# Matrix inverse: second row of a double step multiplied by the pivot, quantising moved to the expert stage, output projection in split passes

### Which function is being tuned?

```python
gram = raw.T @ raw
chol = cholesky(gram + 0.0001 * eye, lower=True)
inv_chol = solve_triangular(chol, eye, lower=True)
q = raw @ inv_chol.T
signs = jnp.sign(jnp.sum(q * raw, axis=0, keepdims=True))
...
output = jnp.sum(out_per_expert * routing_mask[..., None], axis=-2)
...
out = jnp.einsum('bhst,bhtd->bhsd', attn, v)
out = out.transpose(0, 2, 1, 3).reshape(B, S, E)
out = out @ Wo.T
...
def _weight_fake_quant(w):
    scale = jnp.max(jnp.abs(w), axis=1, keepdims=True) / QMAX
    return jnp.clip(_ste_round(w / scale), -QMAX - 1.0, QMAX) * scale
```

### What was edited?

In `prepare`, VectorE forms the second row of a double step as (second row x first pivot) - (first row x the second row's first element), instead of second row - first row x (element / pivot); one instruction falls away. Its side work is cut into half pieces, at most one for each double step, placed by `piece_at`; TensorE's slots begin at step j = 6 instead of 12, `proj` has two buffers, and the loads of x no longer wait for the feed-forward weights. The tail of the inverse has fewer instructions. Row maxima, masks, rounding and clipping of the feed-forward weights move to `experts`: VectorE takes the maxima, GpSimd rounds and clips, TensorE turns 36 blocks in six groups during chunks 2 to 4, and ScalarE copies them out. In `attention`, heads and `wo` are split into high and low fp32r parts and multiplied in three passes; VectorE forms the low part of the heads, and ScalarE takes over the copy of the result.

```diff
-        proj = s.sb("proj", [P, CH])
+        proj = s.sb("proj", [P, 2, CH])
...
@@ -172,9 +152,26 @@
         for kind, n in slots:
             slot_of[kind, n] = at
             at += 1 if kind == "modulation" or (kind, n) == ("fold", 0) else TILES
-        for i in range(5):
-            slot_of["turn", i] = at + 2 * i
-        FIRST_SLOT = 12
+        LAST_SLOT = at
+        FIRST_SLOT = 6
+
+        def step_after(kind, n):
+
+            size = 1 if kind == "modulation" or (kind, n) == ("fold", 0) else TILES
+            return (slot_of[kind, n] + size - 1 + FIRST_SLOT) // 2
+
+
+        wanted = [(step_after("project", c) + 3, "low", c, h) for c in range(CHUNKS) for h in range(2)]
+        later = [(step_after("fold", i) + 2, "fold_low", i, h) for i in range(3) for h in range(2 if i else 1)]
+        later += [(step_after("modulation", 0) + 1, "modulation", i, 0) for i in range(KT)]
+        later += [(step_after("modulation", 0) + 3, "modulation", 0, 1)]
+        later += [(2 + i, "second_bias", i, 0) for i in range(3)]
+        piece_at = {}
+        for first, kind, n, part in wanted + sorted(later):
+            while first in piece_at:
+                first += 1
+            piece_at[first] = (kind, n, part)
+        assert max(piece_at) < R // 2 - 1
 
         with nc.Block() as block:
 
...
-
                         sp.dma_start(raw_t[:, :], io["raw_t"]).then_inc(ld_raw_t, 16)
-                        sp.wait_ge(ld_ffn, 16 * 7)
                     sp.dma_start(w["x"][:, :, c * CH:(c + 1) * CH], io["x"][c]).then_inc(ld_x[c], 16)
...
                 sp.wait_ge(ld_late, 16)
+                sp.wait_ge(ld_ffn, 16 * 7)
...
-                    need(act, proj_low, c)
+                    need(act, proj_low, 2 * (c - 1))
...
                 project(2)
                 fold(2)
-                shift(range(0, 6))
-                project(3)
-                shift(range(6, 2 * MT))
-                project(4)
...
+                for c in range(3, CHUNKS):
+                    project(c)
...
+                for i, name in enumerate(("wq", "wk", "wv")):
+                    split(name, i)
...
-                    occupy(nc, w, bank[6], 4 if j < FIRST_SLOT else 2)
+                    occupy(nc, w, bank[6], 2 if FIRST_SLOT <= j < FIRST_SLOT + LAST_SLOT else 5)
+                pe.wait_ge(row_used, R // 2 + 1)
...
+                def low(c, h):
                     v.wait_ge(proj_high, c + 1)
-                    part = w["hid"][R:P, c * CH:(c + 1) * CH]
-                    nc.vector.tensor_tensor(part, proj[R:P, :], part.bitcast(F32), ALU.subtract).then_inc(proj_low, 1)
-
-                def fold_low(i):
+                    half = slice(h * CH // 2, (h + 1) * CH // 2)
+                    part = w["hid"][R:P, c * CH:(c + 1) * CH][:, half]
...
+                    kind, i, part = piece_at.get(n, (None, 0, 0))
+                    if kind == "low":
+                        low(i, part)
+                    elif kind == "fold_low":
+                        if i == 0:
+                            selection()
+                        fold_low(i, part)
+                    elif kind == "modulation":
+                        modulation(i, part)
+                    elif kind == "second_bias":
+                        second_bias(i)
...
@@ -519,13 +425,13 @@
                     v.wait_ge(row_ready, j + 1)
                     me.add(nc.vector.reciprocal(col[:, 0:1], first_row[:, 0:1]))
                     v.wait_ge(row_ready, j + 2)
-                    me.add(nc.vector.tensor_copy(second[:, :], second_row))
+                    me.add(nc.vector.tensor_scalar(second[:, :], second_row, first_row[:, 0:1], None, ALU.mult))
                     me.wait(me.n - 1)
-                    me.add(nc.vector.tensor_scalar(col[:, 2:3], second_row[:, 0:1], col[:, 0:1], -1.0, ALU.mult, ALU.mult))
                     me.add(nc.vector.scalar_tensor_tensor(col[:, 1:2], elim[:, j:j + 1], col[:, 0:1],
                                                           w["below"][:, j:j + 1], ALU.mult, ALU.mult))
                     me.wait(me.n - 1)
-                    me.add(nc.vector.scalar_tensor_tensor(second[:, :], first_row, col[:, 2:3], second[:, :], ALU.mult, ALU.add))
+                    me.add(nc.vector.scalar_tensor_tensor(second[:, :], first_row, second_row[:, 0:1], second[:, :],
+                                                          ALU.mult, ALU.subtract))
                     me.wait(me.n - 1)
                     me.add(nc.vector.scalar_tensor_tensor(rows, first_row, col[:, 1:2], rows, ALU.mult, ALU.add))
                     me.wait(me.n - 1)
@@ -533,13 +439,11 @@
                     me.link(nc.vector.scalar_tensor_tensor(col[:, 1:2], elim[:, j + 1:j + 2], col[:, 0:1],
                                                            w["below"][:, j + 1:j + 2], ALU.mult, ALU.mult))
                     nc.vector.scalar_tensor_tensor(rows, second[:, :], col[:, 1:2], rows, ALU.mult, ALU.add).then_inc(row_used, 1)
-                    side(j - FIRST_SLOT)
-                    side(j - FIRST_SLOT + 1)
+                    side(j // 2)
                     v.wait_ge(row_used, j // 2 + 2)
 
-                me.link(nc.vector.tensor_tensor(scratch[:, :], elim[:, 0:R], ident[0:R, 0:R], ALU.mult))
-                nc.vector.tensor_reduce(col[:, 3:4], scratch[:, :], AX_X, ALU.add).then_inc(chol_done, 1)
-                nc.vector.sem_inc(m_copied, 1)
+                nc.vector.scalar_tensor_tensor(scratch[:, :], elim[:, 0:R], 1.0, ident[0:R, 0:R], ALU.mult, ALU.mult,
+                                               accum_out=col[:, 3:4]).then_inc(chol_done, 1)
                 v.wait_ge(m_turned, 1)
                 nc.vector.tensor_copy(inv_t[:, :], bank[0][0:R, 0:R]).then_inc(m_copied, 1)
                 v.wait_ge(root_ready, 1)
@@ -548,14 +452,13 @@
                 me.link(nc.vector.tensor_scalar(col[:, 6:7], col[:, 6:7], 0.5, None, ALU.mult))
                 me.link(nc.vector.reciprocal(col[:, 5:6], col[:, 6:7]))
                 v.wait_ge(q_ready, 1)
-                me.link(nc.vector.tensor_scalar(q_t[:, 0, :], bank[1][0:R, 0:R], col[:, 5:6], None, ALU.mult))
-
-                me.link(nc.vector.tensor_tensor(scratch[:, :], q_t[:, 0, :], raw_t[:, :], ALU.mult))
-                me.link(nc.vector.tensor_reduce(col[:, 7:8], scratch[:, :], AX_X, ALU.add))
+
+                me.link(nc.vector.scalar_tensor_tensor(scratch[:, :], bank[1][0:R, 0:R], 1.0, raw_t[:, :], ALU.mult, ALU.mult,
+                                                       accum_out=col[:, 7:8]))
                 me.link(nc.vector.tensor_scalar(col[:, 7:8], col[:, 7:8], 0.0, 2.0, ALU.is_ge, ALU.mult))
-                me.link(nc.vector.tensor_scalar(col[:, 7:8], col[:, 7:8], -1.0, None, ALU.add))
-                me.link(nc.vector.tensor_scalar(q_t[:, 1, :], q_t[:, 0, :], col[:, 7:8], None, ALU.mult))
-                nc.vector.tensor_copy(q_t[:, 0, :], q_t[:, 1, :]).then_inc(q_signed, 1)
+                me.link(nc.vector.tensor_scalar(col[:, 7:8], col[:, 7:8], -1.0, col[:, 5:6], ALU.add, ALU.mult))
+                nc.vector.tensor_scalar(q_t[:, :, :], bcast_mid(bank[1][0:R, 0:R], 2), col[:, 7:8], None,
+                                        ALU.mult).then_inc(q_signed, 1)
                 v.wait_ge(q_turned, 1)
                 high = w["mix_high"][:, :].rearrange("p (a r) -> p a r", a=2)
                 me.link(nc.vector.tensor_copy(high, bcast_mid(bank[2][:, 0:R], 2)))
...
+        ROWS = 2 * MT + KT
+        GROUP = 6
+        TURN_STEPS = {(2, 0): 0, (2, 5): 1, (3, 0): 2, (3, 5): 3, (4, 0): 4, (4, 5): 5}
+        LARGEST_STEPS = {(0, 0): 4, (0, 1): 5, (0, 2): 6, (0, 3): 7}
...
+                def turn(i):
+
+                    if i == 0:
+                        pe.wait_ge(ints_ready, ROWS)
+                    need(pe, turned_used, i)
+                    out = gate_bank[1][:, :].bitcast(BF16)
+                    for b in range(GROUP):
+                        last = nc.tensor.transpose(out[:, b * P:(b + 1) * P], ints[:, GROUP * i + b, :], w["ident_b"][:, :])
+                    last.then_inc(ints_turned, 1)
+
...
                         second_layer(c, n)
+                        if (c, n) in TURN_STEPS:
+                            turn(TURN_STEPS[c, n])
...
+                def turned_copy(i):
+
+                    act.wait_ge(ints_turned, i + 1)
+                    nc.scalar.activation(w["ints_t"][:, i * GROUP * P:(i + 1) * GROUP * P],
+                                         gate_bank[1][:, 0:GROUP * P // 2].bitcast(BF16), ACT.Copy).then_inc(turned_used, 1)
...
+                        if (c, n - 1) in TURN_STEPS:
+                            turned_copy(TURN_STEPS[c, n - 1])
...
+                    if c == 1:
+                        masks()
+                    if c == 3:
+                        v.wait_ge(ints_ready, ROWS)
                     for n in range(NE):
+                        if (c, n) in LARGEST_STEPS:
```

(94 more changed lines are left out.)

158 lines of the change are left out of this document (53 added, 105 removed).

### What did one profiled run look like?

How to read it: one execution, slowest core, us unless ns; L and a number is a source line. 1 busy time by engine, 2 the same in 40 slices (tenths; PEclk the granted TensorE clock), 3 DMA queues, 4 the chain that set the end, 5 groups by cost and what they waited for, 6 DMA issues and landing times. The chain is left out here.

```text
span 576.9 us, 12083 instructions
## 1 busy us (share of the span) xinstructions
PE 507.5 (88%) x4504; PEld 352.8 (61%) x4510; DVE 426.0 (74%) x1012; ACT 360.8 (63%) x682; POOL 164.9 (29%) x205
## 2 busy tenths in 40 slices
PE   7887768799999999999998699999998665998797
PEld 3564535467888878788886467777777452333333
DVE  4997967757666586766764588888888177599877
ACT  0265974446464655646453467888889392899593
POOL 2000000090010101100000377777776065456300
PEclk9999977999999999999999989999999777899979
DMA  7760000003222232322210000000000000000024
GB/s 196 251 260 1 2 0 0 1 7 114 85 93 86 88 86 77 103 76 97 81 47 1 1 2 4 2 4 3 3 4 3 1 1 1 2 0 1 0 95 197
DMA packets 16554, 29.93 MB, mean 52 GB/s; under 512 B 4696, under 2 KB 4984, under 8 KB 16240
## 3 DMA queue, kind: packets, MB, share of 16 engines
q1 hardware_dynamic: 13312, 25.56, 13.2%
q10 hardware_dynamic: 3056, 3.56, 2.0%
q0 software_dynamic: 128, 0.03, 0.0%
HBM read 24.84 MB, written 4.31 MB: 51 GB/s over the span
## 5 line engine op out<-in xcount | busy, mean ns | idle before, releaser
L942 ACT ACTIVATE moe_high<-moe_act_h 128x512 fp32r<-128x512 f32 x64 | 40.4, 631 | 61.6 <-DVE moe_act_h L1024 60.5
L1313 POOL TENSOR_TENSOR att_probs<-att_probs,att_inv 128x512 f32<-128x512 f32 x64 | 67.7, 1088 | 32.9 <-DVE att_inv L1274 32.9
L1089 POOL COPY mask_pad<-gate_high 128x32 f32<-128x32 f32 x16 | 6.1, 410 | 214.9 <-POOLq L601 111.4
L1007 DVE TENSOR_TENSOR moe_low<-moe_act_h,moe_high 128x512 fp32r<-128x512 f32 x64 | 46.0, 719 | 26.5 <-ACT moe_high L942 25.4
L1024 DVE TENSOR_TENSOR moe_act_h<-moe_act_h,big 128x512 f32<-128x512 f32 x56 | 38.6, 688 | 19.9 <-ACT moe_act_h L953 19.9
L834 PE MATMUL moe_bank<-moe_high,w_high 128*128 128x512 f32 x128 | 51.3, 400 | 2.2 <-DVE moe_low L1007 2.0
L953 ACT ACTIVATE moe_act_h<-moe_bank,b 128x512 f32<-128x512 f32 x64 | 43.7, 683 | 12.2 <-PE moe_bank L805 12.0
L1344 ACT ACTIVATE att_probs_t<-att_bank 128x512 f32<-128x512 f32 x64 | 37.4, 610 | 21.1 <-PE att_bank L1201 21.1
L834 PE MATMUL moe_bank<-moe_high,w_low 128*128 128x512 f32 x128 | 50.3, 393 | 0.0
L834 PE MATMUL moe_bank<-moe_low,w_high 128*128 128x512 f32 x128 | 50.3, 393 | 0.0
L1643 PE MATMUL ffi_bank<-ffi_xq,gu_t 128*128 128x512 bf16 (+1 forms) x188 | 46.3, 392 | 3.8 <-DVE big L1668 3.3
(11 more groups left out here) (273 smaller groups left out, 1240.7 us busy)
## 6 DMA issues: line engine op xcount, KB each, us to landing
big<-gate_dram SPq DMA_DIRECT2D x56, 256.0 KB, 3.1
x_all<-in_x SPq DMA_DIRECT2D x8, 512.0 KB, 6.4
out<-ffo_y SPq DMA_DIRECT2D x8, 512.0 KB, 2.6
big<-in_w ACTq DMA_DIRECT2D x1, 1024.0 KB, 8.7
big<-in_w SPq DMA_DIRECT2D x1, 1024.0 KB, 9.7
big<-in_down ACTq DMA_DIRECT2D x1, 704.0 KB, 6.9
big<-in_gate ACTq DMA_DIRECT2D x1, 640.0 KB, 4.7
big<-in_up ACTq DMA_DIRECT2D x1, 640.0 KB, 5.9
```

The costliest lines, as they stand in the source:

```text
L942: nc.scalar.activation(high[:, n % 2, :], act_h[:, n % 2, :], ACT.Copy).then_inc(high_ready, 1)
L1007: nc.vector.tensor_tensor(low[:, n % 2, :], act_h[:, n % 2, :], high[:, n % 2, :].bitcast(F32), ALU.subtract).then_inc(low_ready, 1)
L1313: nc.gpsimd.tensor_tensor(part, part, bcast_last(inv[:, g, :], SEQ), ALU.mult).then_inc(norm_ready, 1)
```

### How long did it take before?

| what | us |
|---|---|
| median of three runs | 575.59 |
| the profiled execution's own time | 578.72 |
| its span in the profile | 576.9 |
| TensorE (PE) busy | 507.5 |
| VectorE (DVE) busy | 426.0 |
| ScalarE (ACT) busy | 360.8 |
| GpSimd (POOL) busy | 164.9 |

### What did the forecast say?

VectorE was taken to pace the inverse and TensorE to be full in the experts. Inverse -16, experts +6 and attention -3.5 summed to -13.5 us, so 562 us, range 554 to 569.

### Did it help?

The edit saved 1.5% of the run time.

The changed kernel took 567.12 us (median of four runs, 566.29 to 568.97) against 575.62 us; the ratio is 0.985, with a 95% interval of 0.981 to 0.989. That is 8.5 us less.

What follows compares the result with a forecast made beforehand.

Steps and rivals of the forecast that it cites:

- The way that the gain comes about in the inverse: Matrix inverse: removing quantising, masks, whole splits, ScalarE waits and one chained VectorE instruction takes 16 us off.
- the price of the transposes: Expert stage: 36 TensorE transposes of the quantised weights, at 1.03 us per eight, cost 4 us.
- the gain in attention: Attention: fp32r passes save 0.45 us over 16 quads, 7 us; waits and ScalarE's store leave 3 to 4 us.
- The step's length: Matrix inverse: a double step takes 1.93 us, with one of nine chained VectorE instructions, issued about 0.12 us apart, removed.
- the 28 later steps: Inverse, fourth step to last: 70.55 us falls to 54.0 plus 2 us of waits on early loads and ScalarE.
- The shortened tail: End of the matrix inverse: the shortened tail gives 1.0 us.
- The price in the expert stage: Expert stage, where TensorE is full: the quantising comes back at 6 us, 4 for transposes and 2 for the rest.
- the other 2 us: Expert stage: eight row maxima, ScalarE's six copies and GpSimd's 44 instructions beside VectorE cost 2 us together.
- GpSimd finished in time: Expert stage: GpSimd should be done before the third chunk asks for the integers.
- the strongest way to no gain: Experts: GpSimd late, TensorE stalls at third chunk, its clock drops; attention gains nothing: 577 us (within 1%: 0.09).

### Why the time fell within the forecast range, and which terms of the forecast were wrong

The prediction was 562 us, faster, in a range of 554 to 569; the kernel took 567.1 us against 575.6, ratio 0.985 (0.981 to 0.989). It gained 8.5 us where 13.5 were forecast. The way that the gain comes about in the inverse was right; the price of the transposes and the gain in attention were not.

**The main cause.** The kernel is faster because quantising the feed-forward weights no longer stands between the double steps of the matrix inverse. From its first to its last double step the inverse went from 77.1 to 64.9 us. With nothing but the quantising left out of the kernel before, it took 69.3 us, and the whole kernel 568.5 us against 576.9 on the same chip (95% interval of the ratio 0.982 to 0.993): 7.8 of the 12.2 us, of which some 1 us may be TensorE's lower clock at the end of the inverse in the trace of before, by an estimate. 5.4 us of the 7.8 were lost in two double steps of 4.24 and 5.64 us, to a chain over the engines: in one VectorE's clip waited 2.08 us for ScalarE's rounding, in the other a reciprocal waited 3.23 us for TensorE, whose transposes waited for ScalarE's copies. Half pieces of side work, earlier slots, the second buffer of the projection and the rest of the new order gave 3.2 us more (66.1 us with the division still in place); these were not taken apart. That left 1.2 us, by the two traces, for the multiply by the pivot.

**The step's length was forecast too short.** The prediction took 1.93 us a step, since one of nine chained VectorE instructions falls away and they issue 0.12 us apart. A step without side work is 1.98 us, and with the division put back 2.04 us. The instruction was worth 0.06 us, because the multiply that now reads the row from PSUM holds up the next instruction for 0.19 us where the copy held it up for 0.13. And a half piece of 0.41 us was taken to vanish in the gap between two steps; it adds 0.12 us to the step (2.10 us). Together with waits the 28 later steps took 58.9 us where 56.0 stood in the sum. The shortened tail, forecast to give 1.0 us, gave 1.3.

**The price in the expert stage came out near its sum by luck.** 6 us were forecast, 4 for the transposes and 2 for the rest. The traces show 6.4 us, with other terms. The 36 transposes cost 2.0 us, 0.34 for each group of six. The 4 us came from eight transposes that took 1.03 us in the trace of before, where TensorE was at 1.2 GHz; at 2.4 GHz the same trace has eight of them in 0.46 us, which makes 2.1 us for 36. The quantising as a whole cost 2.5 us by the changed kernel's trace (170.4 against 167.9 us between the same two markers with it left out), and 1.8 to 2.3 by four others, so of the other 2 us at most 0.5 came. 2.5 us more came from TensorE's clock: from 99.4 to 106.2 us it was at 1.2 GHz and not 2.4, just as the stage began, and its start took 8.4 us where it takes 5.8 at the full clock. TensorE had stood idle for 3.3 us ahead of it. Seven traces have this idle time. The clock fell in it or soon after it in five of them (the changed kernel, and with the attention of before, the moved split, or the quantising left out of either kernel), for 3.4 or 6.8 us, and not in the one with the division put back, nor in that of before, where it had fallen earlier, in routing. So it is common, but no fixed price of the change. The last 1.4 us of the stage are not explained. The last projections, behind these 6.4 us, took 1.7 us more; their trace has 3.4 us at the lower clock where that of before has none.

GpSimd finished in time, as forecast, but with nothing to spare: its last piece ended at 155.58 us, and TensorE's first transpose of the third chunk, which waited for it, started at 155.64, about 0.24 us later than products follow each other there. So the strongest way to no gain, a long stall at that place, was missed by little. The slowing of VectorE that it spoke of is there, 803 ns against 688 for a product of two SBUF tiles, but VectorE has room in that stage. The Trainium skill, "GPSIMD Engine Reference", section 1 (Specifications), says that GpSimd shares its SBUF interfaces with VectorE and that instructions with two SBUF inputs contend; the trace agrees, the sum with one operand in PSUM staying at 685 ns.

**Attention's 3.5 us did not come; this is the step that failed.** With the attention of before put back the kernel takes 567.7 us, the same time within some 3 us, and quads 4 to 16 take 90.3 us against 91.0 with the split. The prediction took 0.45 us a quad as TensorE's gain (1.89 us in full fp32 against twelve passes at 0.12 us), 7 us in all, and counted half of it because VectorE has to wait for ScalarE's copy. The gain itself was sized wrong. From the first product of the projection to the next instruction on TensorE it was 1.82 us and is 1.64 to 1.71, a gain of 0.14 us a quad, 2.2 us over 16. The next instruction overlaps 0.07 of the 1.89 us, and twelve times 0.12 leaves out that the first pass holds up the second for 0.24 us and the last holds up what follows for about 0.2.

VectorE's wait is there: it used to find its copy ready and then waited 0.38 us for the scores, and now it waits 0.57 us for the high part, then splits, and the maxima start 0.4 us after the scores are there. But on average it costs the quad nothing. From the mask products to the projection, with the maxima in between, TensorE took 3.54 us and takes 3.50 on average (3.35 to 3.78). What gives the gain back is a run of products that did not change: from the first of the 64 score products to the next mask products it was 1.14 us in every quad and is 1.37 on average, up to 1.70, with pauses that the profile puts down to issue. 0.23 us a quad lost there is more than the 0.14 won. What causes these pauses was not tried and stays open. With the split between the second and the third maximum, VectorE no longer waits for ScalarE at the head of its step, and the quads take 94.1 us all the same: the score products stay stretched, at 1.42 us, and the stretch from the mask products to the projection grows to 3.74.

**The unchanged end of the kernel.** The two profiled executions are 12.7 us apart, 4 more than the medians. The stretch from the last squares of attention to the end, whose code is the same, was 115.6 and 112.1 us long, at mean clocks of 0.89 and 0.94 of the full one. Reading the pair of traces alone would have made the change too good.

### What carries over to other kernels?

Side work in the gaps of a serial chain is free only up to the gap's width, and work that is itself a chain over engines brings its waits along: move it to a stage where another engine is the limit and its own engines have room. An instruction removed from a chain is worth the issue spacing that goes with it, counted after what its replacement adds, 0.06 us and not 0.125 here. Before a price is read off a row, look at the clock in that stretch: the transposes were priced at twice their cost. And price a product that is replaced by the time until its engine's next instruction starts, on both sides of the comparison; busy time on one side and issue spacing on the other made 0.45 us out of 0.14.

### What did the runs show of the hardware that was not expected?

- The next instruction on VectorE follows a 64 x 66 copy from PSUM by 0.13 us, and a 64 x 66 multiply by a scalar, both in PSUM, by 0.19 us.
- VectorE's products of two SBUF tiles slow from 688 to 803 ns beside GpSimd's rounding.
- Eight 128 x 128 bf16 transposes hold TensorE for 0.46 us at 2.4 GHz; the output projection holds it for 1.82 us in full fp32 and for 1.64 to 1.71 in twelve fp32r passes.
- TensorE's clock fell to 1.2 GHz in or soon after 3.3 us of idle time in five traces and not in two others with the same idle time; 6.8 us at the lower clock there cost 2.6 us.
